# Attention value products over four column quarters, with copies and first-pair work re-placed

### What is the reference?

```python
# layer 0 (adaLN with rope on q and k), layer 1 (DiT: shift, scale, gate; biases)
scores = einsum('bqhd,bkhd->bhqk', q, k) * HEAD_DIM ** -0.5
w = softmax(scores, axis=-1)
out = einsum('bhqk,bkhd->bqhd', w, v)          # the value product
x = x + out.reshape(B, L, 128) @ W_out         # layer 1: gated, biased
h = gelu(modulate(layernorm(x)) @ W1 + b1)
x = x + h @ W2 + b2                            # layer 1: gated
```

### Which lines change?

Each value product of 128 x 64 stationary columns becomes two of 128 x 32, for queries 0 to 31 and 32 to 63 of the sequence, and each of the four (sequence, half) parts writes its own 32 partitions of `O_ps`. Apart from that: the copy of the turned output moves from ScalarE to VectorE for the last two items ahead of a feed-forward block (g = 14, 15, 38, 39); the modulation moves from ScalarE to VectorE for pairs 3 and 4 of the two feed-forward blocks (g = 19, 20, 43, 44); the roping of the context's second half moves from the end of VectorE's step 2 to the middle of step 3, behind the first item's maxima; `set_modulation(1, 3)` moves from the start of step 4 to behind that step's maxima.

```diff
@@ -334,6 +334,18 @@
 
             return g + min(max(g - CROSS1 * PAIRS, 0), PAIRS)
 
+        def copied_by_vector(g):
+
+            return attn(g) and (ffn(g + 1) or ffn(g + 2))
+
+        def modulated_by_vector(g):
+
+            return ffn(g) and g % PAIRS in (3, 4)
+
+        def value_bias(g):
+
+            return {SELF1: vec[:, V_BV3:V_BV3 + 1], CROSS1: vec[:, V_BV4:V_BV4 + 1]}.get(kind(g), 0.0)
+
         gate_d = nc.dram_tensor("gate_rows", (B, 2 * D), F32, kind="Internal").ap()
 
         block = stack.enter_context(nc.Block())
@@ -492,6 +504,8 @@
                         wait(act, v_done, valued_index(g - 3) + 1)
                 if ffn(g - 3):
                     wait(act, h_done, ffn_index(g - 3) + 1)
+                if valid(g - 1) and modulated_by_vector(g - 1):
+                    wait(act, xn_ready, g)
                 if kind(g) == CROSS1:
                     nc.scalar.activation(xnT[:, g % 3].rearrange("p c b s -> p (c b s)"), T_ps[:, 0:256],
                                          ACT.Identity).then_inc(xn_ready, 1)
@@ -570,9 +584,8 @@
 
                 if a >= 2:
                     wait(act, y_done, ATTN_ITEMS[a - 2] + 1)
-                value_bias = {SELF1: vec[:, V_BV3:V_BV3 + 1], CROSS1: vec[:, V_BV4:V_BV4 + 1]}.get(kind(g), 0.0)
                 nc.scalar.activation(oT[:, a % 2].rearrange("p b s -> p (b s)"), O_ps[:, 384:512],
-                                     ACT.Identity, bias=value_bias).then_inc(o_ready, 1)
+                                     ACT.Identity, bias=value_bias(g)).then_inc(o_ready, 1)
 
             def gelu(g):
                 n = ffn_index(g)
@@ -590,9 +603,9 @@
             for t in steps():
                 if attn(t - 4):
                     exponentials(t - 4)
-                if attn(t - 5):
+                if attn(t - 5) and not copied_by_vector(t - 5):
                     copy_output(t - 5)
-                if valid(t):
+                if valid(t) and not modulated_by_vector(t):
                     modulate(t)
                 if attn(t - 1) and kind(t - 1) not in ROPE:
                     add_qk_bias(t - 1)
@@ -764,6 +777,32 @@
                                         rden[:, a % 2].rearrange("p (g h) -> p g h", g=2).unsqueeze(3)
                                         .broadcast_to([128, 2, 8, HD]), ALU.mult).then_inc(o_divided, 1)
 
+            def copy_output(g):
+                a = attention_index(g)
+                wait(dve, o_turned, a + 1)
+                wait(dve, y_done, ATTN_ITEMS[a - 2] + 1)
+                nc.vector.tensor_scalar(oT[:, a % 2].rearrange("p b s -> p (b s)"), O_ps[:, 384:512], value_bias(g), None,
+                                        ALU.add).then_inc(o_ready, 1)
+
+            def modulate(g):
+
+                p, k = g % PAIRS, MODS[kind(g)]
+                wait(dve, t_done, g + 1)
+                if attn(g - 3):
+                    if kind(g - 3) == CROSS0:
+                        wait(dve, qk_done, attention_index(g - 3) + 1)
+                    else:
+                        wait(dve, v_done, valued_index(g - 3) + 1)
+                if ffn(g - 3):
+                    wait(dve, h_done, ffn_index(g - 3) + 1)
+                wait(dve, xn_ready, g)
+                dve.wait_ge(mod_ready, 10 if kind(g) == FFN1 else 6)
+                for b in range(2):
+                    i = nc.vector.tensor_scalar(xnT[:, g % 3, 0, b], T_ps[:, S * b:S * b + S],
+                                                mod_scale[:, k, 2 * p + b:2 * p + b + 1],
+                                                mod_shift[:, k, 2 * p + b:2 * p + b + 1], ALU.mult, ALU.add)
+                i.then_inc(xn_ready, 1)
+
             def gate_output(g):
                 n = gated_before(g)
                 wait(dve, y_done, g + 1)
@@ -786,8 +825,6 @@
             for t in steps():
                 if t == 0:
                     set_modulation(0, 1)
-                if t == 4:
-                    set_modulation(1, 3)
                 if t == DIT_STEP - 1:
                     silu()
                 if attn(t - 3):
@@ -799,17 +836,25 @@
                     gate_output(t - 6)
                 if attn(t - 3):
                     join_maxima(t - 3)
+                if t == 3:
+                    rope_context(1)
+                if t == 4:
+                    set_modulation(1, 3)
                 if valid(t - 6):
                     add_residual(t - 6, gy[:, gated_before(t - 6) % 2] if kind(t - 6) in (SELF1, FFN1) else output_of(t - 6))
                 if valid(t + 1) and not scaled(t + 1):
                     normalise(t + 1)
+                if copied_by_vector(t - 5):
+                    copy_output(t - 5)
+                if modulated_by_vector(t):
+                    modulate(t)
                 if attn(t - 1) and kind(t - 1) in ROPE:
                     rope(t - 1)
                     rope_sum(t - 1)
                 if valid(t + 2):
                     statistics(t + 2)
-                if t in (1, 2):
-                    rope_context(t - 1)
+                if t == 1:
+                    rope_context(0)
                 if t == DIT_STEP:
                     set_gates()
                     set_modulation_dit()
@@ -955,9 +1000,10 @@
                 if a == 0:
                     pe.wait_ge(mod_ready, 6)
                 for hp in range(8):
-                    for b in range(2):
-                        at = 2 * VC * hp
-                        i = matmul(O_ps[64 * b:64 * b + 64, at:at + 2 * VC], P[:, a % 2, b, hp], values[:, b, hp])
+                    for part in range(4):
+                        b, at = part // 2, 2 * VC * hp
+                        queries = slice(32 * (part % 2), 32 * (part % 2) + 32)
+                        i = matmul(O_ps[32 * part:32 * part + 32, at:at + 2 * VC], P[:, a % 2, b, hp, queries], values[:, b, hp])
                 i.then_inc(av_done, 1)
 
             def turn_output(g):
```

### Where does the old version spend its time?

One profiled execution on the slowest core, in us unless ns is written; L12 is line 12 of the kernel. 1 busy time (PEld: TensorE's weight loads), 2 busy tenths in 40 slices (PEclk: granted clock), 3 DMA queues, 4 the chain that ended last, 5 costly groups with the idle time before them and its releaser, 6 DMA issues.

```text
span 197.2 us, 5989 instructions
## 1 busy us (share of the span) xinstructions
PE 182.2 (92%) x2016; PEld 132.9 (67%) x2016; DVE 150.1 (76%) x489; ACT 129.2 (65%) x373; POOL 121.7 (62%) x196
## 2 busy tenths in 40 slices
PE   7899689999999999899999799999999999896994
PEld 2566566666576657587997476667666667585994
DVE  5487967888999899865652977999999978953543
ACT  3766456666644653469779778876677777479761
POOL 4465545665677757423438987899888767734620
PEclk9999789999999999999999999999999999999999
DMA  5994000000000000000730000000000000000101
GB/s 141 384 397 124 5 3 3 5 2 7 3 6 3 5 3 5 2 8 3 148 68 0 2 5 3 8 7 2 5 2 7 2 8 3 5 3 0 30 27 53
DMA packets 8597, 7.38 MB, mean 37 GB/s; under 512 B 2900, under 2 KB 7288, under 8 KB 8568
## 3 DMA queue, kind: packets, MB, share of 16 engines
q1 hardware_dynamic: 8096, 6.83, 11.9%
q10 hardware_dynamic: 472, 0.18, 0.5%
HBM read 6.21 MB, written 0.54 MB: 34 GB/s over the span
## 4 chain that ended last, share of the span: by engine, by line
PE 56%; DVE 15%; issue 10%; ACT 8%; DMA 6%; SPq 1%; POOL 1%; DVEq 0%; ACTq 0%; POOLq 0%
PE ST_ps L820 15%; PE O_ps L820 14%; PE QK_ps L820 10%; PE ST_ps L938 8%; PE VY_ps L820 5%; DMA ctxT<-in_ctxT 3%; ACT P L564 3%; DMA flat<-mx 3%; DVE mk L731 3%; PE O_ps L966 2%; PE T_ps L855 2%; ACT hT L586 2%; DVE turned L712 2%; DVE stats L681 2%; ACT L586 1%
## 5 line engine op out<-in xcount | busy, mean ns | idle before, releaser
L411 POOL TENSOR_TENSOR QM<-qkT,const 128x512 f32<-128x512 f32 x64 | 65.4, 1042 | 37.9 <-DVE qkT L723 17.3
L564 ACT ACTIVATE P<-ST_ps 128x1024 f32<-128x1024 f32 x32 | 32.8, 1026 | 47.3 <-PE ST_ps L938 47.3
L420 POOL TENSOR_TENSOR rstd<-var,minus_half 128x1 f32<-128x1 f32 x56 | 30.4, 547 | 24.4 <-DVE var L687 24.4
L731 DVE TRANSPOSE_TENSOR_REDUCE mk<-ST_ps 128x32 f32<-128x1024 f32 x32 | 40.0, 1250 | 3.4 <-PE ST_ps L820 3.1
L820 PEld LDWEIGHTS O_ps<-VM,P 128*64 128x64 f32 x768 | 24.4, 138 | 18.3 <-issue 18.1
L820 PE MATMUL QK_ps<-xnT,w 128*128 128x128 f32 x224 | 33.7, 286 | 1.0 <-ACT hT L586 0.9
L820 PEld LDWEIGHTS QK_ps<-xnT,w 128*128 128x128 f32 x224 | 28.9, 196 | 2.4 <-issue 1.8
L507 ACT ACTIVATE xnT<-T_ps,mod_shift,mod_scale 128x64 f32<-128x64 f32 x80 | 28.6, 421 | 1.0 <-DVE mod_shift L621 0.5
L820 PE MATMUL ST_ps<-QM,qkT 64*64 64x512 f32 x192 | 26.9, 614 | 0.8 <-ACT P L564 0.7
L820 PE MATMUL O_ps<-VM,P 128*64 128x18 f32 x768 | 26.7, 212 | 0.1
L938 PE MATMUL ST_ps<-flat,negsel 128*128 128x512 f32 x64 | 23.9, 456 | 2.9 <-DMA flat<-mx 2.9
(11 more groups left out here) (84 smaller groups left out, 298.3 us busy)
## 6 DMA issues: line engine op xcount, KB each, us to landing
w<-in_w SPq DMA_DIRECT2D x2, 512.0 KB, 7.8
gate_rep<-gate_rows SPq DMA_DIRECT2D x2, 512.0 KB, 6.1
ctxT<-in_ctxT SPq DMA_DIRECT2D x1, 512.0 KB, 6.5
w<-in_w SPq DMA_DIRECT2D x2, 256.0 KB, 7.4
ctx<-in_ctx SPq DMA_DIRECT2D x1, 512.0 KB, 10.1
flat<-mx SPq DMA_DIRECT2D x32, 8.0 KB
out_x<-x SPq DMA_DIRECT2D x8, 64.0 KB, 1.5
w<-in_w SPq DMA_DIRECT2D x1, 448.0 KB, 5.8
```

Of the source, the lines that this page charges most:

```text
L411: nc.gpsimd.tensor_tensor(QM[:, a % 3, b], q, hp_mask, ALU.mult).then_inc(qm_ready, 1)
L420: nc.gpsimd.tensor_tensor(rstd[:, g % 2, i:i + 1], var[:, g % 2, i:i + 1], minus_half[:], ALU.pow).then_inc(rstd_done, 1)
L564: nc.scalar.activation(P[:, a % 2].rearrange("p b h s -> p (b h s)"), ST_ps[:, 1024 * (a % 2):1024 * (a % 2) + 1024], ACT.Exp, scale=SCALE ...
L731: nc.vector.tensor_reduce(mk[:, a % 2], ST_ps[:, 1024 * (a % 2):1024 * (a % 2) + 1024].rearrange("p (j q) -> p q j", q=32), AX.X, ALU.max, ...
```

### What were the times without the change?

| | before |
|---|---|
| median of three runs | 199.9 us |
| the profiled execution's own time | 198.99 us |
| its span in the profile | 197.2 us |
| PE busy | 182.2 us (92%), 2016 matmul records |
| PEld (weight loads) | 132.9 us (67%), 2016 records |
| DVE busy | 150.1 us (76%) |
| ACT busy | 129.2 us (65%) |
| POOL busy | 121.7 us (62%) |
| value products, matmul records (`O_ps<-VM,P` and `O_ps<-ctx_VM,P`) | 768 and 256 |
| chain that ended last: PE; DVE; issue; ACT; DMA | 56%; 15%; 10%; 8%; 6% |
| chain: PE O_ps at the matmul helper's line | 14% |

### Did it help?

The kernel now needs 3.7% less time.

The changed kernel takes 192.54 us, median of four runs (192.25 to 192.76), against 200.12 us for the kernel before: a ratio of 0.9627, 95% interval 0.9601 to 0.9652, so 3.7% faster. The profiled execution took 192.76 us, its span is 190.9 us.

What follows compares the result with a forecast made beforehand. The prediction took TensorE to bound the attention blocks, with VectorE close behind. From 199.9 us it took off 4.5 (split), 2.5 (first pairs) and 2 (block changes), giving 190.9 us, between 186.5 and 196.5.

Steps and rivals of the forecast that it cites:

- 4.5 us for the split: Attention blocks: shorter value products save 6.5 us over 32 items, of which VectorE lets a part through, counted as 4.5 us.
- 2.5 us for the first pairs: First pairs: most of TensorE's 1.70 us wait for the maxima's DMA and part of the slow clock go, 2.5 us.
- 2 us for the two entries of the feed-forward blocks: Both block changes: output copy and modulations leave full ScalarE for VectorE, which has room, 2 us together.
- The value product gets shorter since quarters load side by side, to 0.9 us: Value product on TensorE: 64 records about 11 ns apart take 0.9 us, 0.2 us less an item.
- The strongest way to a slower kernel: Value products: twice the records at 29 ns each, about 2.0 us a product, about 224 us; slower by over 2%: 0.06.
- In the rope blocks VectorE lets part of the saving through, until it is full: 1.2 us in 14: From 50 to 64 us: VectorE can give at most 1.2 us in 14 before it is full.
- In SELF1 0.5 us in 10: Later attention stretch, 120 to 130 us: VectorE can give at most 0.5 us in 10 before it is full.
- The cost that was named: First pairs: the second scores then wait for the roping of the context; no separate size given.

### Why the prediction came out inside its range, and which step of it failed

The forecast was 190.9 us (186.5 to 196.5), from 4.5 us for the split, 2.5 us for the first pairs and 2 us for the two entries of the feed-forward blocks. Measured were 192.5 us, 3.7% faster. The main cause, shown by experiments, is in two nearly equal parts that need each other. From the start of the third item's column maxima to the end the kernel before took 169.2 us and the changed one 163.6. With the value product back in halves and all other edits kept this way took 167.3 us, so the split saves 3.7 us, nearly all in SELF1 and around the feed-forward blocks. With the copies and modulations back on ScalarE and all else kept it took 167.4 us, so they save 3.8 us. Each was measured with the other in place; without the other, each saves only 1.8 to 1.9 us. Ahead of the third maxima the first pairs' order adds 2.5 us, and a start that was 1.8 us later in the changed kernel's trace takes most of that back.

- **The value product gets shorter since quarters load side by side, to 0.9 us.** Right mechanism, too cautious a size. The forecast took 11 ns from record to record from the score product's loads; it is 8.9 ns, and the product takes 0.74 us instead of 1.11. The same matmuls quarter after quarter take 1.90 us, and that kernel 215.2 us. The strongest way to a slower kernel that the forecast named (records at the old 29 ns, 224 us) did not come for the order in the diff, and comes close when neighbours share a quarter. The Trainium skill, in "TensorE: Matmul & The Clock Gate", section "Why this matters for your kernels", says to place small outputs at PSUM partitions 32j to 32j+32, so that each gets a column group of its own. The trace agrees, for the in-turn order only: 8.9 ns against 27 ns.
- **In the rope blocks VectorE lets part of the saving through, until it is full: 1.2 us in 14.** This is the step that failed. The forecast treated VectorE's idle time (14 less 12.81 us busy) as room for TensorE's saving. The stretch of twelve steps took 50.00 us before and after, where that rate would have given up to 4.3 us (1.2 / 14 x 50). The idle time is not room: VectorE waits in it for a projection that TensorE issues behind the turning of the output that VectorE divided just before, so both engines stand still in turn. The forecast's starting point, that TensorE is the bound in the attention blocks, was wrong for SELF0: the chain of the kernel before ran through this wait already, with TensorE idle 0.21 us a step for the division. With the turning placed behind the projection the twelve steps took 46.79 us, and 48.26 with the product in halves.
- **In SELF1 0.5 us in 10.** Met: 42.50 us became 40.57, with the split alone and with all edits, 1.9 in 42.5. Here ScalarE copies q and k and there is no rope on VectorE, so this ring is not there, and the chain of waits before the change ran through TensorE's value product for part of the time.
- **The first pairs: 2.5 us.** Met to the tenth, though not in every part: from the second item's projection to the third maxima 15.32 us before, 12.82 after. The 1.70 us wait for the maxima's DMA is gone, and the granted clock stays at 1.00 where it had averaged 0.66. The cost that was named, the second scores waiting for the context's roping, did not show: those scores started 1.21 us behind the start of the projection ahead of them in both kernels. In its place TensorE's wait for the first division grew from 0.71 to 1.56 us. No run undid this order alone: all six traces with the new order have 12.82 to 12.86 us for the stretch, with either product and with or without the moves, and the two with the old order 15.32 and 14.78. Roping and modulation were not told apart.
- **The two entries of the feed-forward blocks: 2 us.** This term was too small: 3.8 us, 3.1 of it at FFN1. A missing part was the clock. Once the value products are short, TensorE waits 1.29 us for ScalarE there instead of 0.94, and the granted clock falls to a mean of 0.68 over 4 us, at the half level (1.2 of 2.4 GHz) while it lasts. With everything but the moves the stretch from the last maxima to the end therefore took 28.09 us, where the kernel before took 26.74; with all edits it is 24.96, at full clock. Against the kernel before, where the clock did not fall at this place, the edits other than the split saved 1.9 us at this end (26.74 to 24.85) and 0.45 us around FFN0 (29.94 to 29.49), close to the forecast. The 1.2 us between these 1.9 and the 3.1 us at FFN1 go with the clock; no kept trace has the longer wait there without the fall, so the clock's share is read from traces and not isolated.

That the total came out near is in part luck. The split gave 3.7 us for the 4.5 counted, nothing of it in the rope blocks, and the moves 3.8 for the 2 counted. But the two share 1.9 us that each gives only with the other in place, so 10.0 us of parts made 8.1 us in the trace, and the later start took 1.8 us of these.

### What carries over to other kernels?

Before you credit a saving on a busy engine, follow the chain through a second and third round of the loop in every block, not only in the busiest stretch, and look for a ring of the same length beside it: where an engine's in-order program puts work that waits for a partner in front of work the partner waits for, idle time on both is not room, and the cure is the order. When two rings tie, neither edit shows its full worth alone. And after a cut on one engine look again at the places where that engine already waits, since a longer wait can cost its clock as well.

### What did the runs show of the hardware?

- Value-product loads of 128x64 in two column halves, taken in turn, stand (1.11 - 0.21) / 31 = 29 ns apart; loads of 128x32 in four quarters in turn 8.9 ns; loads of 128x32 one after another in one quarter 27 ns. So a column group takes 27 ns for a record of 32 columns and, by an estimate that takes the two halves to load side by side, 2 x 29 = 58 ns for one of 64. Four groups fully side by side would give 27 / 4 = 6.8 ns a record; measured are 8.9, so neighbours cost each other a little, and what sets the rest is not shown. All of these matmuls use all 128 rows. The Trainium skill's "TensorE: Matmul & The Clock Gate", section "Part 3: Packing small matmuls — row/col tiling", says that a load overlaps with running matmuls only when its row group differs; here only the column groups differ and the loads do overlap (64 load records within 0.64 us beside 64 matmul records within 0.74 us, from 25.59 us on in the changed kernel), so the measurement decides.
- TensorE's clock fell to its half level after waits of 1.70 us (first pairs, before) and of 1.29 us (entry of FFN1 without the moves), not after the 0.94 and 0.77 us at the same entry before the change. But the length of a wait alone does not decide. The changed kernel's trace has a wait of 1.56 us at full clock, and two others 1.58 and 1.59 us at the same place:

```profile
29.04 0.33 PE L1012 MATMUL O_ps<-const,o 128*128 128x128 f32 x1 [1.56 <-DVE o L776]
```
- At the very start the clock rose at different times: the second burst of four warming records took 1.96 us in the traces of the kernel before and of the other edits alone, and 3.24 to 3.76 us in the six others, one of them with the product in halves. The second item's projection then started at 12.65 and 13.06 us, or at 13.94 to 15.94. It moves the start by 1 to 3 us. Both early rises are in kernels with the product in halves, but so is a late one, and no value product had run by then; what sets it stays open.
